# A graph kernel: small inputs loaded in row order and transposed on chip, message buckets of 608 places with only places 384 to 607 cleared

### What does this kernel compute?

```python
h = relu(layernorm(x))
# layer 1: gated messages, summed by source node
gate = silu(edge_attr @ W1.T + b1) @ W2.T + b2            # edge_attr (E, 40)
gate = gate + sum(emb[type[src]] * (emb[type[dst]] @ adaptW.T), -1)
cw   = where(d < 6, 0.5 * (cos(pi * d / 6) + 1), 0)       # d = edge_weight
msg  = gate * h[dst] * (cw * node_vec[dst])[:, None]
agg  = segment_sum(msg, src) / clip(segment_sum(node_vec[dst], src), 1e-8)
x    = x + layernorm(h + agg) * gamma + beta
# layer 2: five steps of propagation, with loops on all nodes
h = relu(layernorm(x)); y = h
w = dinv[row] * dinv[col]
for _ in range(5):
    y = 0.2 * segment_sum(w[:, None] * y[row], col) + 0.8 * h
out = x + y
```

### What does the change do?

The small arrays (`emb`, `adaptW`, `node_type`, `node_vec`, `W1`, `W2`) were loaded transposed, element by element. They are now loaded in row order into a spare part of `rows`, transposed by TensorE into PSUM and copied by VectorE; the logit table is built ahead of the work on the edges. A bucket has 608 places, and only places 384 to 607 are cleared, one transfer per table that reads 16 partitions of `zeros`; the flag also chooses the general path when a bucket holds fewer than 384 rows. A unit is read as 19 places per partition, each table on 32 partitions, where it was 20 places, five of each table on all partitions. Two iotas of GpSimd move from the start of the edge stage to its end.

```diff
@@ -30,7 +30,8 @@
 GW = H + 1 + NEL
 ACC_ROWS = 6400
 MW = H + 2
-CAP = 5 * P
+CAP = 608
+LEAST = 384
 TAB_ROWS = LO * CAP
 NTAB = HT
 K = 5
...
+            spare = rows.rearrange("p j f -> p (j f)")[:, T:LO * (H + 1)]
+            emb_nat, adapt_nat = spare[0:NEL, 0:G], spare[0:G, G:2 * G]
+            w1_nat, w2_nat = spare[0:2 * H, 64:64 + 2 * R], spare[0:2 * H, 144:144 + 2 * H]
+            type_nat, mult_nat = spare[0:LO, 240:240 + TE], spare[0:LO, 365:365 + TE]
+            loaded_nat, type_cast, nat_mm, nat_ready = sem("loaded_nat"), sem("type_cast"), sem("nat_mm"), sem("nat_ready")
...
-            zero_cols = ACC_ROWS // P * (H + 1)
-            zero_pieces = [(c, min(c + zero_cols, TAB_ROWS // P * MW)) for c in range(0, TAB_ROWS // P * MW, zero_cols)]
+            RUN = (CAP - LEAST) // 16 * MW
             ways = [(n, g) for n in (0, 2, 1) for g in range(BT // 4)]
             columns = {0: src_c, 1: dst_c, 2: wt_c[:, :]}
-            WEIGHTS = 12
+            WEIGHTS = 6
+            NAT = 8
 
             def clear(eng, tables_of):
                 for table in tables_of:
-                    for c, end in zero_pieces:
-                        eng.dma_start(table[0:TAB_ROWS, :].rearrange("(p r) f -> p (r f)", p=P)[:, c:end],
-                                      zeros[:, 0:end - c]).then_inc(zeroed, 16)
+                    eng.dma_start(table[0:TAB_ROWS, :].rearrange("(j r) f -> j (r f)", r=CAP)[:, LEAST * MW:CAP * MW]
+                                  .rearrange("j (c w) -> c j w", w=RUN),
+                                  zeros[0:16, 0:RUN].unsqueeze(1).to_broadcast([16, LO, RUN])).then_inc(zeroed, 16)
...
-                    p.wait_ge(loaded_nodes, 16 * 6)
+                    p.wait_ge(nat_ready, 1)
                     node_rows(0, 2 * LO // 5)
...
-                    a.dma_start(emb_t[:, :], emb.rearrange("n g -> g n")).then_inc(loaded_weights, 16)
-                    a.dma_start(adapt_t[:, :], adaptW.rearrange("i k -> k i")).then_inc(loaded_weights, 16)
+                    a.dma_start(emb_nat, emb).then_inc(loaded_nat, 16)
+                    a.dma_start(adapt_nat, adaptW).then_inc(loaded_nat, 16)
+                    a.dma_start(type_nat.bitcast(I32), node_type.rearrange("(j p) -> j p", p=TE)).then_inc(loaded_nat, 16)
+                    a.dma_start(mult_nat, node_vec.rearrange("(j p) -> j p", p=TE)).then_inc(loaded_nat, 16)
+                    a.wait_ge(consts, 2)
+                    for s in range(2):
+                        a.dma_start(w1_nat[H * s:H * s + H, R * s:R * s + R], W1).then_inc(loaded_nat, 16)
+                        a.dma_start(w2_nat[H * s:H * s + H, H * s:H * s + H], W2).then_inc(loaded_nat, 16)
                     for some in (slice(0, SPREAD), slice(SPREAD, TE)):
-                        a.dma_start(ntype[some, :], node_type.rearrange("(j p) -> p j", p=TE)[some, :]
-                                    ).then_inc(loaded_nodes, 16)
                         a.dma_start(xn[some, :, :], x.rearrange("(j p) f -> p j f", p=TE)[some, :, :]
                                     ).then_inc(loaded_nodes, 16)
-                        a.dma_start(mult[some, :], node_vec.rearrange("(j p) -> p j", p=TE)[some, :]
-                                    ).then_inc(loaded_nodes, 16)
-                    a.wait_ge(consts, 2)
                     for s in range(2):
-                        a.dma_start(w1_pair[R * s:R * s + R, H * s:H * s + H], W1.rearrange("h r -> r h")
-                                    ).then_inc(loaded_weights, 16)
-                        a.dma_start(w2_pair[H * s:H * s + H, H * s:H * s + H], W2.rearrange("o i -> i o")
-                                    ).then_inc(loaded_weights, 16)
                         a.dma_start(w2_pair[2 * H:2 * H + 1, H * s:H * s + H], b2.unsqueeze(0)
...
+                    t.wait_ge(loaded_nat, 16 * NAT)
+                    t.wait_ge(type_cast, 1)
+                    for n, (to, nat) in enumerate(((ps_first[0:G, 0, 0:NEL], emb_nat), (ps_first[0:G, 0, 128:128 + G], adapt_nat),
+                                                   (ps_first[0:TE, 1, 0:LO], type_nat), (ps_first[0:TE, 1, 64:64 + LO], mult_nat),
+                                                   (ps_first[0:2 * R, 2, 0:2 * H], w1_nat),
+                                                   (ps_first[0:2 * H, 2, 128:128 + 2 * H], w2_nat))):
+                        k = nat.shape[0]
+                        m = t.transpose(to, nat, ident[0:k, 0:k])
+                    m.then_inc(nat_mm, 1)
+                    t.wait_ge(nat_ready, 1)
+                    t.matmul(ps_q[0:G, 0:NEL], adapt_t[:, :], emb_t[:, :], start=True, stop=True).then_inc(qt_mm, 1)
+                    t.wait_ge(qt_sb, 1)
+                    t.matmul(ps_l[0:NEL, 0:NEL], q_t[:, :], emb_t[:, :], start=True, stop=True).then_inc(logit_mm, 1)
                     t.wait_ge(raw_ready, 1)
                     for u, (n, g) in enumerate(ways):
                         if u >= 2:
@@ -334,10 +350,6 @@
                                             raw[:, n, :].rearrange("b (p i) -> b i p", i=BT)[:, 4 * g + i, :],
                                             ident[0:NB, 0:NB])
                         m.then_inc(col_mm, 1)
-                    t.wait_ge(loaded_weights, 16 * WEIGHTS)
-                    t.matmul(ps_q[0:G, 0:NEL], adapt_t[:, :], emb_t[:, :], start=True, stop=True).then_inc(qt_mm, 1)
-                    t.wait_ge(qt_sb, 1)
-                    t.matmul(ps_l[0:NEL, 0:NEL], q_t[:, :], emb_t[:, :], start=True, stop=True).then_inc(logit_mm, 1)
...
+                    v.wait_ge(loaded_nat, 16 * NAT)
+                    link(v.tensor_copy(type_nat, type_nat.bitcast(I32)))
+                    v.sem_inc(type_cast, 1)
+                    v.wait_ge(nat_mm, 1)
+                    v.wait_ge(padded, 4)
+                    for k, (to, at) in enumerate(((emb_t[:, :], ps_first[0:G, 0, 0:NEL]), (adapt_t[:, :], ps_first[0:G, 0, 128:128 + G]),
+                                                  (ntype[0:TE, :], ps_first[0:TE, 1, 0:LO]), (mult[:, :], ps_first[0:TE, 1, 64:64 + LO]),
+                                                  (w1_pair[:, :], ps_first[0:2 * R, 2, 0:2 * H]),
+                                                  (w2_pair[0:2 * H, :], ps_first[0:2 * H, 2, 128:128 + 2 * H]))):
+                        link(v.tensor_copy(to, at))
+                    v.sem_inc(nat_ready, 1)
+                    v.wait_ge(qt_mm, 1)
+                    v.tensor_copy(q_t[:, :], ps_q[0:G, 0:NEL]).then_inc(qt_sb, 1)
+                    v.wait_ge(logit_mm, 1)
+                    link(v.tensor_copy(rest[:, 0, :], ps_l[0:NEL, 0:NEL]))
+                    split(rest[:, 0, :], rest[:, 1, :], [logit_parts[:, k, H + 1:GW] for k in range(3)])
+                    v.sem_inc(logit_sb, 1)
...
-                    link(v.tensor_reduce(fullest[:, :], bucket_sums[:, :], AX.X, ALU.max))
-                    link(v.tensor_scalar(flags[0:LO, 3:4], fullest[:, :], float(CAP), None, ALU.is_gt))
+                    link(v.tensor_reduce(fullest[:, 0:1], bucket_sums[:, :], AX.X, ALU.max))
+                    link(v.tensor_reduce(fullest[:, 1:2], bucket_sums[:, :], AX.X, ALU.min))
+                    link(v.tensor_scalar(flags[0:LO, 3:4], fullest[:, 0:1], float(CAP), None, ALU.is_gt))
+                    link(v.tensor_scalar(fullest[:, 1:2], fullest[:, 1:2], float(LEAST), None, ALU.is_lt))
+                    link(v.tensor_tensor(flags[0:LO, 3:4], flags[0:LO, 3:4], fullest[:, 1:2], ALU.add))
...
-    TILES = CAP // P
-    UNIT = HT // 2 * TILES
+    UNIT = HT // 2 * CAP // P
+    SHARE = P // (HT // 2)
...
             for n in range(HT // 2):
-                sp.dma_start(parts_in[:, u % RING, 0, n * TILES:(n + 1) * TILES, :].rearrange("p t f -> p (t f)"),
-                             msg_tab[u % 2 * (HT // 2) + n][j * CAP:(j + 1) * CAP, :].rearrange("(p t) f -> p (t f)", p=P)
+                sp.dma_start(parts_in[n * SHARE:(n + 1) * SHARE, u % RING, 0, :, :].rearrange("p t f -> p (t f)"),
+                             msg_tab[u % 2 * (HT // 2) + n][j * CAP:(j + 1) * CAP, :].rearrange("(p t) f -> p (t f)", p=SHARE)
                              ).then_inc(unit_in[u % RING], 16)
...
-        p.iota(node_iota[:, :], [[1, P]], 0, 0, allow_small_or_imprecise_dtypes=True)
-        p.iota(node_iota_t[:, :, :], [[1, P], [0, WIDE]], 0, 0, allow_small_or_imprecise_dtypes=True)
...
+        p.iota(node_iota[:, :], [[1, P]], 0, 0, allow_small_or_imprecise_dtypes=True)
+        p.iota(node_iota_t[:, :, :], [[1, P], [0, WIDE]], 0, 0, allow_small_or_imprecise_dtypes=True).then_inc(iotas, 1)
...
@@ scalar and vector, ahead of the loop over the units @@
+        a.wait_ge(iotas, 2)
+        v.wait_ge(iotas, 2)
```

More of the change, by code:

```diff
@@ L158, in build @@
             image = ssb("image", [P, LO, 3, GW], BF16)
-            bucket_sums, fullest = ssb("bucket_sums", [LO, HT]), ssb("fullest", [LO, 1])
+            bucket_sums, fullest = ssb("bucket_sums", [LO, HT]), ssb("fullest", [LO, 2])
```

(8 more changed lines are left out.)

### What does the profiler show before the change?

How to read it: one execution, slowest core, us unless ns; L and a number is a source line. 1 busy time by engine, 2 the same in 40 slices (tenths; PEclk the granted TensorE clock), 3 DMA queues, 4 the chain that set the end, 5 groups by cost and what they waited for, 6 DMA issues and landing times. The chain is left out here.

```text
span 3459.8 us, 81889 instructions
## 1 busy us (share of the span) xinstructions
PE 2691.0 (78%) x18617; PEld 1840.4 (53%) x18617; DVE 2612.6 (76%) x9563; ACT 2114.1 (61%) x5087; POOL 1638.7 (47%) x1677
## 2 busy tenths in 40 slices
PE   2418888888888777788888777866665399999999
PEld 1205556555655555566655555545564266666666
DVE  3839999999999999999999999979998711111110
ACT  1008888888888888888888888878886000000000
POOL 0717777777777777777777777750000000000000
PEclk9859999999999999999999999987766699999999
DMA  9964454444444544445544455435553466666765
GB/s 220 402 227 115 116 122 116 123 116 121 117 122 116 123 116 123 117 121 118 120 119 119 120 119 120 117 102 150 150 148 106 177 274 246 276 262 243 279 248 198
DMA packets 429642, 557.67 MB, mean 161 GB/s; under 512 B 202974, under 2 KB 414095, under 8 KB 416524
## 3 DMA queue, kind: packets, MB, share of 16 engines
q1 hardware_dynamic: 306239, 447.04, 43.5%
q10 hardware_dynamic: 69457, 61.43, 5.7%
q0 software_dynamic: 53856, 48.03, 4.5%
HBM read 412.56 MB, written 143.70 MB: 161 GB/s over the span
## 5 line engine op out<-in xcount | busy, mean ns | idle before, releaser
L748 POOL DMA_INDIRECT msg_tab<-msg,target x1600 | 1556.2, 973 | 511.9 <-issue 348.9
L814 PE MATMUL ps_rows<-window,dst_t 128*128 128x168 bf16 x4800 | 465.9, 255 | 294.7 <-DVE msg L1065 294.6
L1792 PE MATMUL ps_prop<-chunk,y_parts 125*96 125x504 fp8e4 (+1 forms) x3000 | 622.4, 367 | 0.0
L918 ACT ACTIVATE gate<-ps_gate,adapt_cw,edge_cols 125x48 f32<-125x48 f32 x1600 | 515.2, 397 | 120.7 <-DVE adapt_cw L1101 111.4
L814 PEld LDWEIGHTS ps_rows<-window,dst_t 128*128 128x128 bf16 x4800 | 386.2, 106 | 349.0 <-DVE msg L1065 346.8
L1089 DVE TENSOR_SCALAR code_hot<-code_iota,code_in 128x400 bf16<-128x400 f16 x1800 | 517.3, 323 | 0.0
L1792 PEld LDWEIGHTS ps_prop<-chunk,y_parts 125*96 125x96 f16 x3000 | 361.2, 123 | 237.2
L1820 DVE TENSOR_TENSOR t<-ps_node,yn 125x192 f32<-125x192 f32 (+1 forms) x65 | 22.8, 350 | 585.9 <-PE ps_node L1770 585.9
L1804 ACT ACTIVATE sums_t<-ps_prop 96x500 f32<-96x500 f32 (+1 forms) x65 | 36.8, 566 | 696.8 <-PE ps_prop L1792 696.8
L1095 DVE SCALAR_TENSOR_TENSOR junk_z<-free_idx,ztype,ps_rows 125x119 bf16<-125x119 f32 x1600 | 460.4, 335 | 0.2 <-DVE ztype L1077 0.2
L844 PE MATMUL ps_count<-code_hot,hi_hot 128*128 128x400 bf16 x1800 | 409.6, 336 | 6.3 <-DVE code_hot L1089 4.5
(11 more groups left out here) (229 smaller groups left out, 4216.2 us busy)
## 6 DMA issues: line engine op xcount, KB each, us to landing
chunk<-counts SPq DMA_DIRECT2D x55, 3150.0 KB, 10.3
dst_keys<-dst_rows SPq DMA_DIRECT2D x200, 250.0 KB
parts_in<-msg_tab SPq DMA_DIRECT2D x400, 125.0 KB, 2.2
hi_keys<-hi_rows SPq DMA_DIRECT2D x200, 244.1 KB
counts<-slab ACTq DMA_DIRECT2D x200, 200.0 KB
msg_tab<-zeros SPq DMA_DIRECT2D x30, 1225.0 KB, 26.0
attr<-in_edge_attr_dram SPq DMA_DIRECT2D x200, 156.2 KB
msg_tab<-msg,target POOLq DMA_INDIRECT x1600
```

Of the source, the lines that this page charges most:

```text
L748: p.indirect_dma_start(msg_tab[i], bass.IndirectOffsetOnAxis(ap=target[:, par, i:i + 1], axis=0), msg[:, par, i, :], None).then_inc(scatte ...
L814: m = t.matmul(ps_row[:, g, GW * (i % RB):GW * (i % RB + 1)], dst_t[:, par, TE * i:TE * i + P], window[:, par, k, :], start=(k == 0), stop ...
L918: m = a.activation(gate[:, par, i, 0:H], ps_gate[0:TE, H * i:H * i + H], ACT.Identity, bias=adapt_cw[:, par, i:i + 1], scale=cw_c[:, bass. ...
L1792: m = t.matmul(ps[0:2 * H, n % BANKS, 0:w], y_parts[:, s % 2, j, :], source[:, :, j, :], start=(j == 0), stop=(j == LO - 1))
```

### What were the times without the change?

| | |
|---|---|
| time, median of 3 runs | 3473.17 us |
| the profiled execution | 3461.75 us, span 3459.8 us |
| mean granted TensorE clock | 0.914 |
| busy share of the span | PE 78%, DVE 76%, ACT 61%, POOL 47% |
| DMA, mean over the span | 161 GB/s, 557.67 MB |
| DMA packets | 429642, of which 202974 under 512 B |
| `msg_tab<-zeros` on SP's queue | 30 transfers of 1225.0 KB, median 26.0 us to landing |
| `parts_in<-msg_tab` | 400 transfers of 125.0 KB, median 2.2 us to landing |

### What did the forecast say?

Setup was taken as bounded by full DMA engines, the reading stage by VectorE, 97.65 us busy in 100. 3473 - 30 (setup) - 10 (reading stage) - 4 (iota) = 3429 us, range 3386 to 3446.

### Faster or slower?

About level: a run takes 0.31% more time than it did.

| | before | after |
|---|---|---|
| time, median of 20 runs | 3468.92 us (3460.92 to 3484.94) | 3478.18 us (3473.93 to 3495.77) |
| span of the profiled execution | 3459.8 us | 3475.9 us |
| mean granted TensorE clock | 0.914 | 0.886 |
| DMA, whole span | 557.67 MB | 521.81 MB |
| DMA packets | 429642 | 365484 |

The ratio is 1.0031, 95% interval 1.0020 to 1.0043: the kernel became slower, by about 9 us. 36 MB and 64000 packets are gone, and nothing was gained. Between the two profiled executions the difference of 16.1 us splits into +17.4 us in the setup, +0.8 us in the edge stage (2078.8 to 2079.7), -1.9 us in the reading stage (349.9 to 348.0) and -0.2 us behind it. So the setup is where the time was lost, the very stage from which most bytes were taken.

A forecast was written before the change was run, and what follows sets the result against it.

The forecast's parts named there:

- the term for the setup: Setup: with clears at an assumed quarter rate, 103 GB/s, it ends near 201 us and not 230.7, 30 us earlier.
- the overlap: Setup: clears run from about 20 to 193 us; only the rest of node_parts and the first-edge table follow, ending near 201.
- The case of one eighth, 52 GB/s: Setup, strongest way to end slower: clears take 345 us, setup ends near 375, kernel takes 3603 us.
- VectorE's chain: Setup: without its 32.2 us wait for ps_q, the chain that ended at 188.6 us ends near 145.
- The case of the clears at full rate: Setup: clears at 413 GB/s, setup ends near 162 us, 68 us earlier; kernel takes 3391 us; chance 0.3.
- The iota: Start of the edge stage: the 4.59 us iota leaves, saving 4 us; behind the last scatters it hides under the first load.
- The reading stage: Reading stage: both subtractions shrink from 1000 to 950 elements, 5% of 1.194 us, twice in 100 units, saving 10 us.

### Why was the prediction wrong?

3429 us with a range of 3386 to 3446 was forecast, 45 us better than before; 3478.18 us was measured, 9 us worse.

**The cause.** The clears of the changed kernel read their zeros from 16 neighbouring partitions. With the source as partitions 0, 4, 8 to 60, and nothing else changed, the kernel took 3402.64 us, where the kernel before took 3463.80 on the same chip: 1.7% faster than before, where the changed kernel is 0.3% slower. Its edge stage started at 179.7 us and not at 248.1. With 32 partitions four apart it took 3399.44 us. With the old clears of every place, 48.6 MB for 17.9 MB, but from all 128 partitions, it took 3435.29 us. The narrow source cost more than all the removed bytes and the earlier logit table gave.

**The slow source was seen, what it does to the other transfers was not.** The step that failed is the term for the setup, 30 us earlier where 17.4 us later was measured. It took a quarter of the full 413 GB/s for the clears, 103 GB/s, let them run from 20 to 193 us, let the other transfers pass beside them but for 8 us at the end, and put the start of the edge stage at 201 us. The rate was about right, the overlap was not:

1. The packets of the clears, summed over the trace, took 160 us of the time of all 16 engines (112 GB/s in that time), where 173 us were forecast; from 182 to 222 us it was 104 GB/s for the time they held. The case of one eighth, 52 GB/s, did not come.
2. A packet of the clears holds its DMA engine while it waits: 2800 B took a median of 424 ns from partitions 0 to 15, and 214 ns from 16 partitions four apart. So little passes beside them. From 28 to 248 us the engines' share was 96%, 211 us; 160 us of it are the clears, and the 51 us of everything else add to them. The clears therefore ran from 27.8 to about 230.7 us, 203 us at 88 GB/s. Against the forecast they began 8 us late, took 30 us longer, and 17.4 us were left behind them where 8 were allowed: 47 us in all.
3. The write of `node_parts`, 6.3 MB, was taken to slip in beside the clears. It moved 1.50 MB in 40 us where the kernel before moved 5.10 MB, and 3.4 MB were left when the clears were done. Hence 248 us.

VectorE's chain suffered as well: the 50 gathers of `image` took a median of 21.5 us to land where they took 8.3, and the chain ended at 173.0 us. The forecast had 145, but its own terms, 188.6 less 32.2 us, give 156.4; 155.3 was measured with 32 partitions four apart. The late chain can have cost little of the 47 us, since the engines had a share of 0.96 to 1.00 from 120 to 240 us, and an earlier write would have shared them with the clears; this is argued from the shares, not tried.

The Trainium skill, SBUF — State Buffer, section Door 1, says that a transfer's bandwidth depends on which of 16 ports its partitions reach, four for partitions 0 to 15 and eight for 0 to 31; an estimate by that page's asymptote for four ports, about 109 GB/s, would put the clears at 164 us. The traces agree: the clears from partitions 0 to 15 took 160 us of the engines' time, those from 16 partitions four apart and from 32 neighbours, which by that map reach eight ports each, 74 and 81 us, and those from 32 partitions four apart, which reach all, 54 us. The clears were spread over 203 us because the engines also had the other transfers to do.

**The case of the clears at full rate came out in part.** It had the setup 68 us earlier and the kernel 82 us faster, 3391 us. With 32 partitions four apart the edge stage started at 178.7 us, 52 us earlier than before, and the kernel took 3399.44 us, 64 us less than the kernel before on that chip. That the two times lie so close is in part luck, as the kernel before took 3463.80 us there and the forecast started from 3473. The 16 us that are missing of the 68 are VectorE's chain, which ended at 155.3 us and not at 145, and the write of `node_parts` behind it, which took 23 us and not 17.

**The small loads.** With the old kind of clears put back the edge stage starts at 213.0 us, 17.7 us before that of the kernel before. That is what the loads in row order, the earlier logit table and 5% less to clear are worth together while 48.6 MB are still cleared; VectorE's wait of 32.2 us for `ps_q` did vanish (0.75 us), and with the clears from 32 partitions four apart its chain ended 33.3 us earlier than before; with the old kind of clears the transfers set the end. Clearing only places 384 to 607, from well-placed partitions, is worth another 34 us.

**The iota** was forecast to free 4 us at the start of the edge stage, and freed 4.7: from the first `attr` load to the first computed `hi_t` it took 12.4 us before and 7.7 us after, as VectorE's operation on `w_below`, which took 6.25 us beside the iota, took 1.88 without it. At the far end it was hidden, as forecast: it ends at 2331.3 us, and VectorE's first subtraction, released by the loads, starts at 2331.9. The whole edge stage shows none of it in the changed kernel's profiled execution (+0.8 us), though in the four kernels with other clears it is 4 to 6 us shorter than before (2072.6 to 2075.1 us against 2078.8).

**The reading stage** gave 1.9 us where 10 were forecast, and 2.4 to 5.4 us in the four kernels with other clears, whose code is the same there. The size of an operation was right: the subtractions went from 1194 to 1143 ns, twice in 100 units, 10 us. But what VectorE saved it in part then waited for the next load: 35.0 us in all where it was 26.9. The sum had taken VectorE for the only limit, at 97.65 us busy in 100. Beside it runs a ring of three buffers: TensorE ends a unit, SP issues four loads at about 0.42 us each, the last lands 2.6 us later (2.2 us before). With TensorE's matmuls at the lower clock, 1.92 and 0.82 us a unit in the timeline, that makes 7.0 us, while VectorE is through two units in about 6.5 us; at the higher clock, 1.24 and 0.51 us, it makes 6.0. The lower clock is only part of it. From 2330 to 2590 us the granted clock was 0.71 before and 0.55 after (us, busy us of PE, PEld, DVE, ACT, POOL, clock, DMA share, GB/s; before, after, and the kernel with the old kind of clears):

```profile
2330.00:2590.00 260.00, 167.50 (x1520) 150.30 (x1520) 253.72 (x266) 217.88 (x604) 0.00 (x0) 0.71 0.55 150
```
```profile
2330.00:2590.00 260.00, 182.72 (x1423) 163.62 (x1424) 246.72 (x264) 190.96 (x532) 1.28 (x1) 0.55 0.51 144
```
```profile
2330.00:2590.00 260.00, 167.93 (x1454) 150.25 (x1454) 250.99 (x271) 193.41 (x542) 0.00 (x0) 0.67 0.50 144
```

The third, at 0.67, took 344.4 us for the stage and waited 30.9 us, so near the clock of before only 5.4 of the 10 us were gained. With each table spread over all partitions the landing hardly moved (2.5 us), but an issue took 594 ns for 421 and the stage grew by 12 us, at a clock of 0.56. That the time of issuing lies in the ring fits this, but it is one run on another chip; how the missing 8 us divide between landing, issue and clock is not shown. A deeper ring was not tried.

### What carries over to other kernels?

A DMA's source in SBUF has a width of its own: ask which partitions it touches, not only how many bytes it moves and in what runs, and spread a constant source over all of them with a stride. Price a narrow transfer by the time for which it holds the DMA engines, and add the time of the other transfers to it; here 160 and 51 us. A DMA share of 1.00 at 125 GB/s is the sign to look for. When the engine that is nearly always busy gets less to do, look first at the ring of loads that feeds it, for it may be as long.

### What was not expected of the hardware?

- A slow stream drags the others with it. With the clears at about 90 GB/s the whole core moved 114 to 181 GB/s from 120 to 210 us, and gathers issued by GpSimd landed after 21.5 us instead of 8.3.
- The choice of partitions alone, with the same count, runs and bytes, moved the clears' landing from 81.4 to 35.9 us, and the median packet of 2800 B from 424 to 214 ns. With 32 partitions four apart, in runs of 1.4 KB, the core moved 343 GB/s in all from 60 to 90 us.
- A load onto every fourth partition took SP 594 ns to issue, a load onto 32 neighbours 421 ns. The two were measured on different chips.
